# Turning the feed-forward input by DMA and splitting the weight rounding between POOL and ScalarE in a transformer layer

**Profiler page.** The page is one execution under the profiler, slowest core; times in us unless marked ns, Lnnn a source line. Parts: engine busy times, 40 slices in busy tenths (PEclk is TensorE's granted clock), DMA queues, the critical chain, the costliest instruction groups (busy, mean ns, idle before and its releaser), DMA issues. The chain is left out here.

```text
span 1498.8 us, 28511 instructions
## 1 busy us (share of the span) xinstructions
PE 1347.8 (90%) x10246; PEld 949.7 (63%) x10246; DVE 962.3 (64%) x2460; ACT 758.6 (51%) x1473; POOL 668.5 (45%) x907
## 2 busy tenths in 40 slices
PE   5686777799899999999899999999899999899997
PEld 3464554476666766667666766667666767666775
DVE  3578998986575756666575756666665657533332
ACT  2585554455554555555554555555454546432432
POOL 2432333544374544544374544544364544244433
PEclk9897999999999999999999999999999999999999
DMA  5677644553474535754574635754463535300000
GB/s 191 192 213 224 189 134 134 147 113 82 109 148 96 131 76 106 146 120 103 101 155 85 143 76 105 147 111 106 99 132 87 142 69 121 69 29 15 15 1 29
DMA packets 306445, 168.22 MB, mean 112 GB/s; under 512 B 227968, under 2 KB 281600, under 8 KB 306304
## 3 DMA queue, kind: packets, MB, share of 16 engines
q1 hardware_dynamic: 306304, 166.39, 46.9%
HBM read 84.48 MB, written 25.17 MB: 73 GB/s over the span
## 5 line engine op out<-in xcount | busy, mean ns | idle before, releaser
L711 ACT ACTIVATE prob<-prob,peak 128x256 f32<-128x256 f32 x512 | 229.8, 498 | 73.8 <-DVE peak L921 73.8
L1220 PE MATMUL Y<-down_q,room 128*128 128x512 fp8e4 x1024 | 262.3, 379 | 1.0 <-POOL room L621 1.0
L1143 PE MATMUL J<-xnT,W 128*128 128x512 f32 x512 | 251.5, 617 | 10.3 <-ACT xnT L695 10.3
L979 DVE SCALAR_TENSOR_TENSOR room<-room,J 128x512 f32<-128x512 f32 x113 | 77.8, 688 | 240.5 <-ACT room L763 240.4
L921 DVE CUSTOM_DVE_ANT_0 prob<-S,band,neg_score_scale 128x256 f32<-128x256 f32 x512 | 225.5, 478 | 9.2 <-PE S L1084 5.4
L609 POOL TENSOR_TENSOR o_n<-o_raw,rinv 128x128 f32<-128x128 f32 x128 | 53.7, 420 | 389.2 <-DVE rinv L950 389.2
L1205 PE MATMUL J<-xT_hi,up_q 128*128 128x256 f16 x904 | 203.6, 273 | 18.6 <-DVE xT_lo L971 18.6
L1205 PE MATMUL J<-xT_hi,gate_q 128*128 128x256 f16 x848 | 191.1, 273 | 19.5 <-DVE xT_lo L971 17.3
L763 ACT ACTIVATE room<-J,sig_scale 128x512 f32<-128x512 f32 x113 | 77.5, 686 | 249.5 <-PE J L1205 249.5
L1205 PE MATMUL J<-xT_lo,up_q 128*128 128x256 f16 x904 | 203.5, 273 | 0.0
L1205 PE MATMUL J<-xT_lo,gate_q 128*128 128x256 f16 x848 | 190.9, 273 | 0.0
(11 more groups left out here) (128 smaller groups left out, 2512.0 us busy)
## 6 DMA issues: line engine op xcount, KB each, us to landing
spill<-split SPq DMA_DIRECT2D x64, 256.0 KB, 2.7
Qp<-spill SPq DMA_DIRECT2D x128, 128.0 KB, 2.9
Kp<-spill SPq DMA_DIRECT2D x128, 128.0 KB, 3.0
x_in<-in_x SPq DMA_DIRECT2D x32, 256.0 KB, 4.0
room<-in_w_up SPq DMA_DIRECT2D x16, 512.0 KB, 6.4
room<-in_w_gate SPq DMA_DIRECT2D x16, 512.0 KB, 4.3
room<-in_w_down SPq DMA_DIRECT2D x16, 512.0 KB, 5.0
X<-in_x SPq DMA_DIRECT2D x32, 256.0 KB, 3.0
```

The lines of the kernel that those rows point to most:

```text
L711: e = nc.scalar.activation(prob[:, U % PROBS, a, :], prob[:, U % PROBS, a, :], ACT.Exp, bias=peak[:, U % PROBS, a:a + 1], scale=-1.0)
L979: nc.vector.scalar_tensor_tensor(sig[:, q % 2, :], sig[:, q % 2, :], 1.0, FF_ps[FF_BANK[FF_NUMBER[("U", q)]]][:], ALU.add, ALU.mult).then_ ...
L1143: e = pe.matmul(dst[:], W[:, part, c, g * P:(g + 1) * P], xnT[:, c, :], start=(c == 0), stop=(c == DC - 1))
L1220: e = pe.matmul(Y_ps[t][:], h[:, q % HELD, part, (a * HT + t) * P:(a * HT + t + 1) * P], down_q[:, 2 * pair + a, :], start=(pair == 0 and ...
```

**Starting point.**

| | us |
|---|---|
| time, median of 3 runs (lowest to highest) | 1500.68 (1498.4 to 1501.43) |
| the profiled execution: its own time / its span in the trace | 1500.58 / 1498.8 |
| busy over the span: TensorE / VectorE / ScalarE / POOL | 1347.8 / 962.3 / 758.6 / 668.5 |
| busy from 80 to 330 us (250 us): TensorE / VectorE / ScalarE / POOL | 192.9 / 224.1 / 140.9 / 96.2 |
| busy from 390 to 1240 us (850 us): the same | 807.9 / 552.0 / 453.4 / 416.2 |
| busy from 1240 to 1420 us (180 us): the same | 174.1 / 85.5 / 77.4 / 74.7 |

**Reference program.**

```python
def ternary_quant(w):
    scale = jnp.mean(jnp.abs(w)) + 1e-8
    return jnp.clip(jnp.round(w / scale), -1.0, 1.0) * scale

def attn(x, W_qkv, W_out, b_out):          # 16 heads of 32, window 128
    q, k, v = split(x @ W_qkv)
    q, k = q * cos + rotate_half(q) * sin, k * cos + rotate_half(k) * sin
    scores = where((j <= i) & (j >= i - 128), q @ k.T / sqrt(32), min)
    return (softmax(scores) @ v) @ W_out + b_out

def ffn(x, W_up, W_gate, W_down):          # 512 -> 2048 -> 512
    wu, wg, wd = ternary_quant(W_up), ternary_quant(W_gate), ternary_quant(W_down)
    return (silu(x @ wu.T) * (x @ wg.T)) @ wd.T

x = x + layernorm(attn(layernorm(x), ...))
x = x + layernorm(ffn(layernorm(x), ...))
```

**Patch.** The normalised feed-forward input is split into its high and low f16 parts in SBUF (`xs`) and turned by a DMA for each tile, where TensorE turned it in f32. Rounding is done by POOL (times the inverse mean, plus 1.5 * 2^23) and ScalarE (sign of the result less the same constant), where VectorE made two comparisons. The buffers of the weight pieces become four of one kind; 16 of the 48 sums go into the prologue, with loads issued by ScalarE, the others to one a slot, and rounding to slots 6 to 53. The feed-forward part, and with it the turning of probabilities by DMA, begins at slot 58. For tile 0 the turned input is no longer multiplied by the scale of the weights; the rotary tables and the emptying of V are. The first rotation goes from POOL to VectorE. Pieces of the projections move between slots.

```diff
-FF_FIRST = LEAD * UNITS
+FF_FIRST = 58
+BY_PE = FF_FIRST
...
+AHEAD = 12
+SUMMED = 16
+CUT_FIRST = 6
+ROUNDER = 1.5 * 2.0 ** 23
...
-    [("V", 3, (1, 2))],
-    [("V", 3, (3,)), ("T", 0, ()), ("T", 1, ())],
-    [("T", 2, ()), ("T", 3, ()), ("Q", 0, (0, 1))],
-    [("Q", 0, (2, 3))],
-    [("K", 0, (0, 1))],
+    [("V", 3, (1, 2, 3))],
+    [("T", 0, ()), ("T", 1, ())],
+    [("T", 2, ()), ("T", 3, ())],
+    [("Q", 0, (0, 1, 2))],
+    [("Q", 0, (3,)), ("K", 0, (0, 1))],
...
-SUM_SLOTS = {12: 0, 22: 1, 32: 2}
+SUM_SLOTS = {2: 0, 19: 1, 34: 2}
...
-        for t in range(HT):
-            if s == ff_first_slot(half) - HT + t:
-                jobs.append(("FT", half * HT + t))
...
-        xT_hi = sb("xT_hi", [P, 2, DC, HT * P], F16)
-        xT_lo = sb("xT_lo", [P, 2, DC, HT * P], F16)
+        xT = sb("xT", [P, 2, HT, 2 * DC, P], F16)
...
-        raw_sum = room[:, 0:4 * CHUNK].rearrange("p (b n) -> p b n", b=2)
-        raw_cut = room[:, 4 * CHUNK:].rearrange("p (b n) -> p b n", b=2)
+        raw = room[:].rearrange("p (b n) -> p b n", b=4)
...
-            return [c for c in range(3 * CHUNKS) if s == 1 + c * 5 // 8]
+            c = s + SUMMED
+            return [c] if c < 3 * CHUNKS else []
...
-            return [c for c in range(3 * CHUNKS) if s == 16 + c]
+            c = s - CUT_FIRST
+            return [c] if 0 <= c < 3 * CHUNKS else []
...
             def load_for_cut(m):
                 n, k = divmod(m, PIECES)
                 at_least(sp, cut_done, 2 * (m - 1))
-                where = raw_cut[:, m % 2, :]
+                if m < 2:
+                    sp.wait_ge(abs_done, 2 * AHEAD)
+                where = raw[:, 2 + m % 2, :]
...
+            def turn_hidden_input(n):
+                half, t = divmod(n, HT)
+                sp.wait_ge(xs_lo_done, n + 1)
+                at_least(sp, gate_done, (half - 1) * PAIRS)
+                sp.dma_start_transpose(out=xT[:, half % 2, t], in_=xs[:].rearrange("p s k -> p (s k)")
+                                       ).then_inc(ff_turned[t], 16)
...
+                        if s == ff_first_slot(half) - 6 + 3 * t:
+                            turn_hidden_input(half * HT + t)
...
+            def to_whole(c):
+                n, m = c // CHUNKS, c // 2
+                chunk = raw[:, 2 + m % 2, c % 2 * CHUNK:(c % 2 + 1) * CHUNK]
+                pool.wait_ge(cut_loaded[m % 2], 16 * (m // 2 + 1))
+                pool.wait_ge(inverses, n + 1)
+                pool.tensor_scalar(chunk, chunk, inv_mean[:, n:n + 1], ROUNDER, ALU.mult, ALU.add).then_inc(rounded, 1)
...
+            def sign(c):
+                n, m = c // CHUNKS, c // 2
+                at = slice(c % CHUNKS * CHUNK, (c % CHUNKS + 1) * CHUNK)
+                act.wait_ge(rounded, c + 1)
+                nc.scalar.activation(flat[n][:, at], raw[:, 2 + m % 2, c % 2 * CHUNK:(c % 2 + 1) * CHUNK], ACT.Sign,
+                                     bias=minus_rounder[:], saturate=False).then_inc(cut_done, 1)
...
             for t in range(TT):
                 layer_norm(0, t)
+            for m in range(4):
+                load_for_sum(act, m)
+            act.wait_ge(set_up, 7)
+            for job in PREPARED[:TT]:
+                empty(job)
+            for m in range(3):
+                absolute_sums(m)
             act.wait_ge(scales, 7)
...
+                for c in cut_chunk_at(s - 1):
+                    sign(c)
...
-            def cut(c):
-                nc.vector.tensor_scalar(flat[n][:, at], chunk, minus_half_mean[:, n:n + 1], None,
-                                        ALU.is_lt, saturate=False).then_inc(below_done, 1)
-                dve.wait_ge(below_done, c + 1)
-                nc.vector.scalar_tensor_tensor(flat[n][:, at], chunk, half_mean[:, n:n + 1], flat[n][:, at],
-                                               ALU.is_gt, ALU.subtract, saturate=False).then_inc(cut_done, 1)
...
+            def ff_low(n):
+                dve.wait_ge(xs_hi_done, n + 1)
+                nc.vector.scalar_tensor_tensor(xs[:, 1, :], xf[:], XN_SCALE, xs[:, 0, :],
+                                               ALU.mult, ALU.subtract).then_inc(xs_lo_done, 1)
...
-                if kind == "FT":
-                    pe.wait_ge(xf_done, q + 1)
-                    for c in range(DC):
-                        e = pe.transpose(dst[:, c * P:(c + 1) * P], xf[:, q % HT, c * P:(c + 1) * P], ident[:])
-                    e.then_inc(ft_done, 1)
-                    return
...
-                    pe.wait_ge(xT_lo_done, HT * (half + 1))
+                    for t in range(HT):
+                        pe.wait_ge(ff_turned[t], 16 * (half + 1))
...
```

More of the change, by code:

```diff
@@ L44 @@
 LEAD = 2
-BY_PE = LEAD * UNITS
 PROBS, PARTS, TURNED = 4, 2, 4
@@ L95 @@
     [("Q", 1, (0, 1))],
[L96 to L100, removed]
+    [("Q", 1, (2, 3)), ("K", 1, (0,))],
+    [("K", 1, (1, 2, 3))],
+    [("OT", 0, ()), ("OT", 1, ())],
+    [("OT", 2, ()), ("V", 0, (0, 1))],
+    [("V", 0, (2, 3))],
 ]
@@ L142, in last_with_three_banks @@
 def last_with_three_banks():
-    return max(n for n, job in enumerate(JOBS) if job in PREPARED or ENDED[job] <= FF_FIRST - 6)
+    return max(n for n, job in enumerate(JOBS) if job in PREPARED or ENDED[job] <= FF_FIRST - 3)
 THREE = last_with_three_banks()
@@ L159, in ff_jobs_at @@
     jobs = []
-    for half in range(HALVES):
-        for t in range(HT):
-            if s == ff_first_slot(half) - HT + t:
-                jobs.append(("FT", half * HT + t))
     q, odd = divmod(s - FF_FIRST, 2)
@@ L274, in layer @@
         partial = sb("partial", [P, 3, CHUNKS])
-        total, w_mean, half_mean, minus_half_mean = (
-            sb(n, [P, 3]) for n in ("total", "w_mean", "half_mean", "minus_half_mean"))
+        total, w_mean, inv_mean = (sb(n, [P, 3]) for n in ("total", "w_mean", "inv_mean"))
+        minus_rounder = sb("minus_rounder", [P, 1])
         mean_prod = sb("mean_prod", [P, 2])
@@ L358, in ff_emptied, with sum_chunk_at, cut_chunk_at, weights @@
                 at_least(engine, hid_done, n + 1)
-        def sum_chunks_at(s):
-            return [c for c in range(3 * CHUNKS) if s == 1 + c * 5 // 8]
-        def cut_chunks_at(s):
-            return [c for c in range(3 * CHUNKS) if s == 16 + c]
+        def sum_chunk_at(s):
+            c = s + SUMMED
+            return [c] if c < 3 * CHUNKS else []
+        def cut_chunk_at(s):
+            c = s - CUT_FIRST
+            return [c] if 0 <= c < 3 * CHUNKS else []
+        def weights(n, begin):
+            w = (w_up, w_gate, w_down)[n]
+            cols = w.shape[1]
+            rows = w.rearrange("(c p) n -> p c n", p=P)
+            first, at = divmod(begin, cols)
+            if cols >= PIECE:
+                return rows[:, first, at:at + PIECE]
+            return rows[:, first:first + PIECE // cols, :]
+        def sum_home(m):
+            return m % 4 if m < AHEAD else m % 2
+        def sum_turn(m):
+            return sum(sum_home(k) == sum_home(m) for k in range(m + 1))
+        def load_for_sum(engine, m):
+            n, k = divmod(m, PIECES)
+            earlier = [j for j in range(m) if sum_home(j) == sum_home(m)]
+            if earlier:
+                engine.wait_ge(abs_done, 2 * (earlier[-1] + 1))
+            where = raw[:, sum_home(m), :]
+            if n == 2:
+                where = where.rearrange("p (c n) -> p c n", n=D)
+            engine.dma_start(where, weights(n, k * PIECE)).then_inc(sum_loaded[sum_home(m)], 16)
         block = ctx.enter_context(nc.Block())
@@ L384, in store @@
                 sp.dma_start(out_rows[:, n, :], X1[:, k, :]).then_inc(stored[k], 16)
[L386 to L402, removed]
             def load_for_cut(m):
@@ L406, in load_for_cut @@
                 at_least(sp, cut_done, 2 * (m - 1))
-                where = raw_cut[:, m % 2, :]
+                if m < 2:
+                    sp.wait_ge(abs_done, 2 * AHEAD)
+                where = raw[:, 2 + m % 2, :]
                 if n == 2:
                     where = where.rearrange("p (c n) -> p c n", n=D)
-                sp.dma_start(where, raw(n, k * PIECE)).then_inc(cut_loaded[m % 2], 16)
+                sp.dma_start(where, weights(n, k * PIECE)).then_inc(cut_loaded[m % 2], 16)
+            def turn_hidden_input(n):
[4 more added lines that the diff above has]
+                                       ).then_inc(ff_turned[t], 16)
             def turn(U):
@@ L481, in _ @@
             sp.dma_start(band0[:], bands[0]).then_inc(band_in, 16)
-            for m in range(2):
-                load_for_sum(m)
             for t in range(TT):
@@ L505, in _ @@
                     load_tables(i + 1)
-                for m in range(2, 3 * PIECES):
-                    if s == max(1 + 2 * m * 5 // 8 - 2, 0):
-                        load_for_sum(m)
+                for m in range(AHEAD, 3 * PIECES):
+                    if s == max(2 * m - SUMMED - 4, 0):
+                        load_for_sum(sp, m)
                 for m in range(3 * PIECES):
```

(123 more changed lines are left out.)

35 lines of the change are left out of this document (11 added, 24 removed).

**After the run.** The kernel now needs 7.2% less time.

The changed kernel takes 1392.16 us (median of 4 runs, 1389.98 to 1396.07) against 1501.06 us beside it: a ratio of 0.928, 95% interval 0.9254 to 0.9307, that is 109 us less. The profiled execution, the longest of the four, took 1396.07 us, its span 1394.2 us. TensorE is busy 1311.8 us of it (94%), where it was 1347.8 us (90%).

A forecast was written before the change was run, and what follows sets the result against it. The prediction took TensorE to set the pace in the steady stretch (390 to 1240 us) and VectorE to be the limit from 80 to 330 us. Sum: 1501 - 45 - 33 - 9 - 6 = 1408 us, range 1380 to 1442.

The forecast's parts named there:

- DMA turn: Steady stretch and tail: TensorE loses 35.9 us of waits and some 25 us of turning matmuls; booked -45 us.
- part of the freed time will come back as waits on ScalarE and VectorE: After the DMA turn, TensorE would wait on these engines for some of the time saved, so only -45 us was booked.
- Rounding off VectorE: From 80 to 330 us: about 80 us of weight cutting goes to POOL and ScalarE; stretch shortens by about 33 us.
- Feed-forward start at slot 58: Starting six slots earlier takes about 16 us off the tail and adds 7 to slots with room: -9 us.
- Prologue: At the start, the turned input no longer waits 6.6 us for the scale: -6 us.
- the rotation still does: At the start, the rotation still waits for the scale though the turned input no longer does; -6 us booked there.

**Why the prediction was right, and where it was off.**

The forecast was 1408 us (1380 to 1442), the kernel took 1392.16 us: a gain of 109 us where 93 were booked. The main cause of the gain is the one that was booked largest: the feed-forward input no longer goes through TensorE and a bank of PSUM, which was worth 54 us when it was changed alone.

- **DMA turn, booked -45 us, measured -54.** Put alone into the kernel before, it brought the time from 1502.2 to 1447.7 us. The 35.9 us that TensorE had waited for VectorE to empty the turned tiles are gone, and 128 turning matmuls with them. The step that failed is "part of the freed time will come back as waits on ScalarE and VectorE", for which some 16 us were taken off: next to nothing came back. TensorE was the only engine near its limit in the steady stretch (808 of 850 us, VectorE 552), and with this turn alone it was busy 834 of 850 us. A second size was off the other way: the matmuls were taken at 25 us from twelve like them that took 2.8 us in the prologue (that row gives 30 us for 128, so 25 does not follow from it), and putting 128 back without their wait cost 13 us. The twelve lasted 421 ns each, after 11 us in which TensorE had no work, and those in the full stretch 273 ns; such a group does not price matmuls in a full stretch. The two errors cancel in part, and that is luck.
- **Rounding off VectorE, booked -33 us, measured -27.** With the rounding put back on VectorE the changed kernel took 1419.0 us; its first feed-forward product came 26 us later, and VectorE was busy 168 of 188 us (129 in the changed kernel) in the stretch ahead of it. The mechanism is right, the size nearly. POOL was cheaper than booked: 0.70 us a chunk, where its two-input product of the same size, 1.33 us, had been the model. ScalarE's sign was a little dearer, 0.72 us where 0.6 was booked.
- **Feed-forward start at slot 58, booked -9 us, measured -7.4** (1399.6 us with the start back at slot 64).
- **Prologue, booked -6 us, measured between +1.2 and -2.5** at the first score (50.1 us in the trace of the changed kernel, 46.4 to 49.3 in four other traces with the same prologue, 48.9 before). The input is emptied 7.4 us earlier, as said, but the step "the rotation still does" (wait for the scale) looked only at the engines. The loads for the sums of the weights, now issued in the prologue, delay the last part of the attention weights by 4 us in this trace and more than double the time that the spills of Q and K take. With eleven of these loads left out the first score comes 13 us earlier and the kernel takes 1381.7 us. The Trainium skill, page "Trainium Kernel Development and Optimization", section Key Constraints, says that DMAs from the several queues run on the same 16 DMA engines and interleave, so that a second queue saves issue time only. The trace agrees: a spill from one queue takes 5.7 us to land beside loads from another, and took 2.5 us before.
- **Order of the projections, not booked, measured -26 us.** This is the term that the sum lacked. With the old order put back the changed kernel took 1418.4 us. In the old order the turning of the next input started in the slot in which V was finished, and the next Q in the slot of the last turning, so TensorE met a bank or an input that VectorE or ScalarE had not yet emptied, about once a tile: 10.9 and 10.3 us in the wait list of the kernel before, in lines that the prediction did not look at. In the new order each of them starts a slot later, and 4 us of these waits are left. With the old order put back they are 19 us again, so they account for some 15 of the 26 us; TensorE was also busy 9 us longer for the same matmuls, and the cause of that stays open.

The four booked terms measured 54, 27, 7 and about 0 us, 88 together against 93 booked: their errors cancel. What lifts the gain to 109 us is the order. The single differences, 54 + 27 + 26 + 7, make 114 us. They need not add up: the first was measured in the kernel before, the others in the changed one. That half of the order's worth, the 12 us ahead of the first feed-forward product, would have been hidden in the kernel before, where VectorE set the pace there, is likely but was not tried.

**What to carry to other kernels.**

Where TensorE is the limit, list every one of its waits in the steady stretch, not only those that the change names: here two waits of about 1 us each, once a tile, were worth a reordering, and of the 36 us of wait that the DMA turn took off next to nothing came back elsewhere. A turn that goes through PSUM costs the emptying as well as the matmuls, and here the wait was nearly three times the matmuls. When loads are moved to where engines are idle, look at what the DMA engines do there: here two spills on the critical path took 5.5 and 6.0 us beside such loads, and 2.2 and 2.8 us without them.

**What was not expected of the hardware.**

A 128x512 f32 multiply and add with one tensor input took POOL 0.70 us, while its two-input product of the same size takes 1.27 us in the same stretch. Eight turning matmuls of 128 x 128 in f32 take 0.87 us in a full stretch, 0.11 us each, and twelve in the prologue of the kernel before took 2.79 us, 0.23 us each, though the granted clock that the profile gives for 11 to 14 us is 1.00, as in the full stretch.

The Trainium skill, page "VectorE: DVE Perf Modes", section Rules for kernel authors, advises TensorE for turning 128 x 128 where PSUM will do as the destination, and DMA otherwise. The runs here agree with the second half: the turned input had to be emptied from PSUM as two f16 parts before the products could read it. In a stretch that TensorE bounds, the DMA turn was worth 54 us of 1502, and the matmuls alone only 13.
